# Inverse softmax sums moved from the attention stage to the output stage, and score tiles masked in two halves

**Profile.** One profiled execution on the slowest core, in us unless ns is written; L12 is line 12 of the kernel. 1 busy time (PEld: TensorE's weight loads), 2 busy tenths in 40 slices (PEclk: granted clock), 3 DMA queues, 4 the chain that ended last, 5 costly groups with the idle time before them and its releaser, 6 DMA issues.

```text
span 2430.4 us, 45071 instructions
## 1 busy us (share of the span) xinstructions
PE 2383.0 (98%) x12414; PEld 1650.8 (68%) x12414; DVE 1829.1 (75%) x2707; ACT 1593.3 (66%) x3248; POOL 1463.5 (60%) x1365
## 2 busy tenths in 40 slices
PE   9999999999999999999999999999999999999998
PEld 8878888888888886555555555555555555556887
DVE  5899999996865446777777777777777777776544
ACT  3187787787552556677777777777777777776321
POOL 0077877787640236787777777777777777763000
PEclk9999999999999999999999999999999999999999
DMA  6334433443364446888888888888888888879432
GB/s 232 119 101 120 130 106 110 130 112 112 120 211 135 150 133 199 196 177 194 186 197 182 196 183 202 193 184 197 185 198 183 198 183 200 193 145 244 149 109 65
DMA packets 749053, 398.43 MB, mean 164 GB/s; under 512 B 493265, under 2 KB 696145, under 8 KB 748977
## 3 DMA queue, kind: packets, MB, share of 16 engines
q1 hardware_dynamic: 748976, 397.52, 64.6%
HBM read 183.85 MB, written 96.11 MB: 115 GB/s over the span
## 4 chain that ended last, share of the span: by engine, by line
PE 45%; SPq 33%; issue 10%; DMA 8%; DVE 1%; POOL 1%; ACT 1%; POOLq 0%; ACTq 0%; DVEq 0%
SPq L2192 20%; PE banks L206 12%; PE banks L208 11%; PE banks L207 11%; PE banks L1137 8%; DMA inverse_sums<-p_invT 6%; SPq L2199 3%; SPq L2163 2%; SPq L2210 2%; PE banks L436 2%; SPq L2204 1%; SPq L103 1%; SPq L2140 1%; SPq L2157 1%; SPq L104 1%
## 5 line engine op out<-in xcount | busy, mean ns | idle before, releaser
L1058 DVE TENSOR_SCALAR_CACHE_REDUCE flags<-abs_s,thr 128x1376 bf16<-128x1376 f32 x256 | 403.7, 1643 | 1.1
L2521 DVE TENSOR_TENSOR pT_lo<-banks,pT_hi 128x512 f16<-128x512 f32 (+1 forms) x384 | 257.5, 684 | 157.2 <-ACT pT_hi L2443 157.2
L206 PE MATMUL banks<-k_hi,q_hi 128*128 128x416 f16 (+1 forms) x1024 | 342.9, 335 | 8.9 <-DVE t_min L2482 4.5
L207 PE MATMUL banks<-k_lo,q_hi 128*128 128x416 f16 (+1 forms) x1024 | 341.3, 333 | 0.0
L208 PE MATMUL banks<-k_hi,q_lo 128*128 128x416 f16 (+1 forms) x1024 | 341.1, 333 | 0.0
L2443 ACT CAST pT_hi<-banks 128x512 f16<-128x512 f32 x384 | 215.4, 585 | 161.9 <-PE banks L2586 160.9
L2482 DVE CUSTOM_DVE_ANT_0 p_even<-banks,minus_mask,guard_scalars 128x1664 f32<-128x1664 f32 x128 | 249.2, 1947 | 33.3 <-PE banks L208 33.2
L2482 DVE CUSTOM_DVE_ANT_0 p_odd<-banks,minus_mask,guard_scalars 128x1664 f32<-128x1664 f32 x128 | 249.4, 1948 | 30.3 <-PE banks L208 29.4
L2414 ACT ACTIVATE p_even<-p_even,t_min 128x1601 f32<-128x1601 f32 x128 | 209.3, 1635 | 3.0 <-DVE t_min L2486 2.2
L2414 ACT ACTIVATE p_odd<-p_odd,t_min 128x1601 f32<-128x1601 f32 x128 | 209.2, 1634 | 1.0 <-DVE t_min L2486 0.2
L914 ACT ACTIVATE k_sb<-banks,rstd 128x128 f32<-128x128 f32 x392 | 106.8, 384 | 114.6 <-POOL rstd L810 114.6
(11 more groups left out here) (286 smaller groups left out, 6512.3 us busy)
## 6 DMA issues: line engine op xcount, KB each, us to landing
raw<-keys SPq DMA_DIRECT2D x32, 800.5 KB, 4.5
keys<-kT_sb SPq DMA_DIRECT2D x50, 512.0 KB, 5.0
values<-v_sb SPq DMA_DIRECT2D x50, 512.0 KB, 3.6
raw<-values SPq DMA_DIRECT2D x32, 768.0 KB
queries<-qT_sb SPq DMA_DIRECT2D x64, 256.0 KB, 2.7
raw<-queries SPq DMA_DIRECT2D x32, 512.0 KB, 5.3
r_sb<-query_roots SPq DMA_DIRECT2D x32, 512.0 KB, 6.5
inv_b<-inverse_sums SPq DMA_DIRECT2D x64, 256.0 KB, 3.5
```

Of the source, the lines that this page charges most:

```text
L206: pe.matmul(out, a_hi, b_hi, start=start, stop=False)
L207: pe.matmul(out, a_hi, b_lo, start=False, stop=False)
L1058: bits.done(dve.tensor_scalar(flags[:, tt % 2], abs_s[:, tt], thr[:, tt:tt + 1].bitcast(F32), 0.0, ALU.is_lt, ALU.add, accum_out=out[:, tt ...
L2521: dve.tensor_tensor(pT_lo[r, m % RING], t_bank(m)[r], pT_hi[r, m % RING], ALU.subtract).then_inc(pT_lo_done, 1)
```

**Starting point.**

- time, median of 3: 2427.79 us (2426.63 to 2430.8)
- span of the profiled execution: 2430.4 us
- TensorE matmul busy: 2383.0 us (98%)
- TensorE weight load busy: 1650.8 us (68%)
- VectorE busy: 1829.1 us (75%)
- ScalarE busy: 1593.3 us (66%)
- GpSimd busy: 1463.5 us (60%)
- DMA queue 1, share of 16 engines: 64.6%

**Computes.**

```python
q = (hidden_states @ Wq.T).reshape(bsz, q_len, H, HD).transpose(0, 2, 1, 3)
k = (cross_attention_states @ Wk.T).reshape(bsz, kv_len, KVH, HD).transpose(0, 2, 1, 3)
v = (cross_attention_states @ Wv.T).reshape(bsz, kv_len, KVH, HD).transpose(0, 2, 1, 3)
q = _rmsnorm(q, q_norm_w)
k = jnp.repeat(k, GROUPS, axis=1)
v = jnp.repeat(v, GROUPS, axis=1)
k = _rmsnorm(k, k_norm_w)
scale = 1.0 / np.sqrt(HD)
scores = jnp.einsum('bhqd,bhkd->bhqk', q, k) * scale
scores = scores + attention_mask[:, :, :, :kv_len]
probs = jax.nn.softmax(scores.astype(jnp.float32), axis=-1).astype(q.dtype)
out = jnp.einsum('bhqk,bhkd->bhqd', probs, v)
out = out.transpose(0, 2, 1, 3).reshape(bsz, q_len, H * HD)
return out @ Wo.T
```

**Change tried.** VectorE masks a score tile in two halves of two banks. TensorE signals each half when its products are done, and waits for each half of the tile before to be masked. The two minima are joined in the operation that adds the constant. The inverse sums are still computed and stored to memory in the attention stage, but no longer loaded there: VectorE takes the output bank with a scaling by one number for each partition. In the output stage the inverse sums are loaded, broadcast, for each of the 64 steps, and GpSimd multiplies the loaded tile by them, four steps ahead of the product; ScalarE's split waits for that. The first three such steps are done in the last trip of the attention.

```diff
--- before.py
+++ after.py
@@ -1995,9 +1995,9 @@
     pT_lo = chip.at("pT_lo", [P, RING, QW], 15744, F16)
     halves = [chip.at(f"halves{s}", [P, 2 * DW], 44160 + DW * s, F16) for s in range(2)]
     pT_dma = [chip.at(f"pT_dma{s}", [P, 2 * ND, QW], place, F16) for s, place in enumerate((46976, 16768))]
-    o_sb = chip.at("o_sb", [P, 2, QW], 51456)
-    inv_b = chip.at("inv_b", [P, QW], 50560)
+    o_sb = chip.at("o_sb", [P, 2, QW], 20352)
     t_min = chip.small("t_min", [P, 2 * QT])
+    t_half = chip.small("t_half", [P, 2, 2 * QT])
     p_sum = chip.small("p_sum", [P, 2 * QT])
     p_inv = chip.small("p_inv", [P, 32])
     p_invT = chip.small("p_invT", [P, 32])
@@ -2017,7 +2017,7 @@
     tail_done = sem("p_done_a")
     hi_pool, hi_act, lo_dve, lo_pool = sem("h_done"), sem("hT_hi_done"), sem("hT_lo_done"), sem("hT_done")
     turned = [sem(f"pd_in{s}") for s in range(2)]
-    inv_out, inv_in = sem("x_in0"), sem("x_in1")
+    inv_out = sem("x_in0")
     pT_done, pT_lo_done = sem("pT_done"), sem("pT_lo_done")
     pT_hi_act = sem("pT_hi_act")
     pv_done = sem("pv_done")
@@ -2029,6 +2029,10 @@
     def done_down(n):
 
         return done(TT + n)
+
+    def half_done(n, h):
+
+        return done(2 * n + h)
 
     def turn_landed(n):
 
@@ -2197,11 +2201,6 @@
             wait_apart(sp, inv_done, done(2 * unit(i, u) + 1), sp_passed)
             for r in range(P // 32):
                 sp.dma_start(iS[unit(i, u), :, 32 * r:32 * (r + 1)], p_invT[32 * r:32 * r + QT, :]).then_inc(inv_out, 16)
-
-        def load_inverse(i, u):
-            wait_apart(sp, inv_out, inv_landed(4 * unit(i, u) + 3), sp_passed)
-            wait_apart(sp, o_done, done(unit(i, u) - 1), sp_passed)
-            sp.dma_start(inv_b[:], iS[unit(i, u)].rearrange("j q -> (j q)").partition_broadcast(P)).then_inc(inv_in, 16)
 
         def store_o(i, u):
             wait_apart(sp, o_done, done(unit(i, u)), sp_passed)
@@ -2224,8 +2223,6 @@
                 store_inverse(i, u)
             if pos == 5 and after:
                 turn_halves(sp, i, u + 1, 1)
-            if pos == 6:
-                load_inverse(i, u)
             if last_trip(i) and (u, pos) == (1, 6):
                 sp.wait_ge(kq_lo, done(len(KQ) * ITEMS - 1))
                 sp.wait_ge(v_lo_done, done(V_PARTS * ITEMS - 1))
@@ -2395,7 +2392,7 @@
     def split_kq_hi(act, item, slot, n):
         raw, hi, _ = KQ[n]
         act.wait_ge(*((k_in, landed(item)) if n < 2 else (scaled, done(item))))
-        act.wait_ge(s_done, done(QT * 2 * (item - 1) - 1))
+        act.wait_ge(s_done, half_done(QT * 2 * (item - 1) - 1, 1))
         act.copy(hi[slot], raw).then_inc(kq_hi, 1)
 
     def split_v_hi(act, item, slot, n):
@@ -2478,12 +2475,15 @@
     def subtract_mask(dve, i, u, j):
         n = QT * (u % 2) + j
 
-        wait_apart(dve, s_done, done(tile(i, u, j)), dve_passed)
-        dve.tensor_tensor_reduce(banked(p_sb[u % 2][:, j, 0:KP]), psum[:, 0:SB, 0:SW],
-                                 banked(minus_mask[:, j % 2]), guards.score_scale, 3.4028235e38, ALU.add, ALU.min,
-                                 t_min[:, n:n + 1]).then_inc(t_done, 1)
-        wait_apart(dve, t_done, done(tile(i, u, j)), dve_passed)
-        dve.tensor_scalar(t_min[:, n:n + 1], t_min[:, n:n + 1], TOP, None, ALU.add).then_inc(bias_done, 1)
+        for h in range(2):
+            at = slice(SB // 2 * h, SB // 2 * (h + 1))
+            wait_apart(dve, s_done, half_done(tile(i, u, j), h), dve_passed)
+            dve.tensor_tensor_reduce(banked(p_sb[u % 2][:, j, 0:KP])[:, at], psum[:, at, 0:SW],
+                                     banked(minus_mask[:, j % 2])[:, at], guards.score_scale, 3.4028235e38, ALU.add,
+                                     ALU.min, t_half[:, h, n:n + 1]).then_inc(t_done, 1)
+        wait_apart(dve, t_done, half_done(tile(i, u, j), 1), dve_passed)
+        dve.tensor_scalar(t_min[:, n:n + 1], t_half[:, 0, n:n + 1], t_half[:, 1, n:n + 1], TOP, ALU.min, ALU.add
+                          ).then_inc(bias_done, 1)
 
     TOP = 14 * math.log(2)
 
@@ -2530,11 +2530,9 @@
             dve.transpose(p_invT[:], p_inv[:]).then_inc(inv_done, 1)
 
         def take_o(i, u):
-            dve.wait_ge(inv_in, inv_landed(unit(i, u)))
             dve.wait_ge(o_out[u % 2], landed(BODY * i + u // 2 * 2 - 1))
             wait_apart(dve, pv_done, done(pv_step(i, u, NT - 1)), dve_passed)
-            dve.scalar_tensor_tensor(o_sb[:, u % 2], o_bank(i, u), guards.v_up, inv_b[:], ALU.mult, ALU.mult
-                                     ).then_inc(o_done, 1)
+            dve.tensor_scalar(o_sb[:, u % 2], o_bank(i, u), guards.v_up, None, ALU.mult).then_inc(o_done, 1)
 
         def position(i, u, pos):
             after = exists(i, u + 1)
@@ -2558,12 +2556,14 @@
         slot, q = u // 2 % 2, slice(QW * (u % 2) + P * j, QW * (u % 2) + P * (j + 1))
         if j == 0 and u % 2 == 0:
             pe.wait_ge(kq_lo, done(len(KQ) * (2 * i + u // 2 + 1) - 1))
-        pe.wait_ge(t_done, done(tile(i, u, j) - 1))
         for b in range(SB):
+            if b % 2 == 0:
+                pe.wait_ge(t_done, half_done(tile(i, u, j) - 1, b // 2))
             w = slice(0, SW if b < SB - 1 else LAST)
             last = product(pe, psum[:, b, w], q_hi[slot][:, q], q_lo[slot][:, q],
                            k_hi[slot][:, b, w], k_lo[slot][:, b, w], True, True)
-        last.then_inc(s_done, 1)
+            if b % 2:
+                last.then_inc(s_done, 1)
 
     def early_tensor(pe, s):
         if s == 1:
@@ -2650,7 +2650,12 @@
         eng.wait_ge(chip.sem(f"o_out{s}"), landed(B * H // 2 - 1))
 
 
-def output_and_experts(chip, oS, x1S, WoT, AT, routeT, BwT, out):
+def wait_inverses_stored(eng, chip, units):
+
+    eng.wait_ge(chip.sem("x_in0"), landed(TT + 4 * units - 1))
+
+
+def output_and_experts(chip, oS, iS, x1S, WoT, AT, routeT, BwT, out):
 
 
 
@@ -2664,7 +2669,11 @@
     LEAD = RING - 1
     EARLY = {(-2, 6): 0, (-1, 3): 1, (-1, 6): 2}
     EARLY_LOADS = (2, 6, 10)
+    EARLY_SCALED = {(-2, 4): 0, (-1, 1): 1, (-1, 5): 2}
+    AHEAD_O = LEAD + 2
+    IR = 3
     w_raw = raw[:, 0:WR * 2 * D].rearrange("p (r h n) -> p r h n", r=WR, h=2)
+    inv_b = chip.at("inv_b", [P, IR, W], 50560)
     o_raw = raw[:, WR * 2 * D:WR * 2 * D + OR * W].rearrange("p (r n) -> p r n", r=OR)
     QUAD_AT = (AT_C, AT_C + 8 * D, AT_ABS, AT_ABS + 8 * D, AT_ABS + 16 * D, 25088, 25088 + 8 * D, 25088 + 16 * D)
     w_hi = [chip.at(f"wo_hi{c}", [P, 4, D], QUAD_AT[c], F32R) for c in range(QUADS)]
@@ -2695,6 +2704,8 @@
 
     w_in = [sem(f"wo_in{s}") for s in range(WR)]
     o_in = [sem(f"o_in{s}") for s in range(OR)]
+    inv_in, o_scaled = [sem(f"kvw_in{6 + s}") for s in range(IR)], sem("kvw_hi_done")
+    SCALED_BEFORE = 8 + 2 * PRODUCTS + 2
     x1_in, expert_loaded, consts = [sem(f"x1_in{s}") for s in range(2)], sem("consts_in"), sem("ident_done")
     w_hi_done, w_lo_done = sem("wo_hi_done"), sem("wo_lo_done")
     o_hi_done, o_lo_done = sem("o_hi_done"), sem("o_lo_done")
@@ -2737,6 +2748,15 @@
         t, c = tile(n)
         sp.dma_start(o_raw[:, n % OR], oS[t // 2 * QUADS + c, t % 2]).then_inc(o_in[n % OR], 16)
 
+    def load_inverse(sp, n):
+        t, c = tile(n)
+        if n >= IR:
+            sp.wait_ge(o_scaled, SCALED_BEFORE + n - IR + 1)
+        item = t // 2 * QUADS + c
+        sp.dma_start(inv_b[:, n % IR].rearrange("p (u h q) -> p u h q", u=2, h=2),
+                     iS[2 * item:2 * item + 2].rearrange("u (h t) q -> t u h q", t=2)[t % 2].partition_broadcast(P)
+                     ).then_inc(inv_in[n % IR], 16)
+
     def load_x1(sp, t):
         sp.dma_start(x1_sb[:, t % 2], x1S[t * P:(t + 1) * P, :]).then_inc(x1_in[t % 2], 16)
 
@@ -2746,8 +2766,10 @@
         if (u, pos) in FIRST_AT:
             load_w(sp, FIRST_AT[u, pos])
             load_o(sp, FIRST_AT[u, pos])
+            load_inverse(sp, FIRST_AT[u, pos])
         if (u, pos) == (3, 0):
             load_o(sp, WR)
+            load_inverse(sp, WR)
 
     def load_ahead(sp, n):
         if n + WR < JOINT:
@@ -2756,6 +2778,8 @@
         if n + OR < STEPS:
             if tile(n + OR) == (TT - 2, 0):
                 wait_attention_stored(sp, chip)
+                wait_inverses_stored(sp, chip, 2 * B * G)
+            load_inverse(sp, n + OR)
             sp.wait_ge(o_lo_done, n + 1)
             load_o(sp, n + OR)
 
@@ -2792,18 +2816,26 @@
             pool.tensor_tensor(rstd[:, k, t:t + 1], mv[:, k, t, 1:2], chip.minus_half[:, 0:1], ALU.pow
                                ).then_inc(rstd_done[k], 1)
 
+        scale_o(pool, len(EARLY))
         for n in SLOTS:
+            if len(EARLY) < n + AHEAD_O < STEPS:
+                scale_o(pool, n + AHEAD_O)
             for t in range(TT):
                 if phase(n, t) == SUM:
                     root(0, t)
                 if phase(n, t) == EXPERT:
                     root(1, t)
 
+    def scale_o(pool, n):
+        pool.wait_ge(o_in[n % OR], 16 * (n // OR + 1))
```

(10 more changed lines are left out.)

**After the run.** The edit hardly moved the run time (+0.27%).

| | before | after |
|---|---|---|
| median of 20 executions each | 2428.72 us | 2434.81 us |
| span of the profiled execution | 2430.4 us | 2435.8 us |
| ratio, after to before | | 1.0027, 95% interval 1.0021 to 1.0033 |
| first products of the output stage start at | 2225.1 us | 2199.8 us |
| from there to the start of the last high-by-high product | 189.8 us | 219.2 us |

The kernel became slower by 0.27%, some 6 us. (One of the 20 executions after took 12,370 us; the ratio leaves it out.) In the profiled executions the output stage begins 25.3 us sooner and takes 29.5 us longer (differences are taken before rounding), so two large effects nearly cancel; of the 5.4 us between the spans, 4.2 us is their difference and the rest lies behind the last product.

The account below looks back on a forecast made before the run. The prediction took TensorE to bound the kernel where the change acts, the attention stage. Gains of 15 us, 10 us and a few us summed to about 28 us, with no output-stage cost, giving 2400 us, range 2386 to 2422 us.

Parts of the forecast that it names:

- TensorE's gaps bound the attention stage: Attention stage: TensorE is nearly always busy, so only its own gaps can be won back, about 28 us.
- The gain as a sum of separate waits: Attention stage: 15 us from masked-tile waits, 10 us from output-bank waits, a few us from unexplained gaps; about 28 us.
- the masked tile's 24.2 us: Attention stage: TensorE's weight loads waited 92 times for masked score tiles, 24.2 us in 1,000; half counted as gain.
- the gaps of 17.7 us without a named cause: Attention stage: 28 unexplained gaps of TensorE's weight loads, taken as mostly late output banks; a few us of gain.
- The price of the halves, 0.3 us a tile: VectorE's masking in attention: a second fixed cost of perhaps 0.3 us a tile, 1.2 us a unit.
- That rival: Attention stage: second fixed cost makes VectorE late with transposed probabilities, TensorE waits, about 2440 us; slower given chance 0.07.
- GpSimd's pass stays off the path: Output stage: a GpSimd pass of about 1.55 us in each 2.6 us step should add no time.
- the prediction's 2.6 us: Output stage: the time a step was said to take TensorE, about 2.6 us.

**Why the prediction was wrong.**

**The main cause.** The output stage grew by 29.5 us, from 189.8 to 219.2 us, more than the 25.3 us that the attention stage gained. A hold in the load queue and the added loads of the inverse sums did most of it together. The queue that issues all loads comes, once in each row tile, to the store of a finished output tile and waits there; in one such hold it issued nothing for 7.2 us and then the loads of three steps at once. The kernel before had the same hold (53.5 us in seven waits) and lost nothing to it, as its tiles were needed later. In the new kernel each tile has a load of inverse sums beside it, so six loads left the queue together in place of three, and those three tiles took 5.1 to 6.0 us to land. GpSimd has to scale each tile right after it lands, ahead of its small power operation for the norm, and VectorE's norm stands behind a split of the same tile. So the norm came late, and TensorE waited 16.4 us in six waits for the normed tile. With only that store issued three slots later the stage was 16.5 us shorter and the kernel took 2414.14 us, a ratio of 0.9946 (0.9927 to 0.9965) to the kernel before. With the store left in its place and all but the first three loads of the inverse sums left out, the stage was 20.3 us shorter and the kernel took 2410.62 us (0.9928, interval 0.9911 to 0.9944). Either removal takes most of the cost away, so it is the two together that made the kernel slower.

**TensorE's gaps bound the attention stage: right.** The prediction put the gain at about 28 us, from waits for masked tiles and for the output bank. The stage ended 25.3 us sooner in the profile after, and 26.9 to 33.9 us sooner in four more kernels with the same attention code; read from single executions, these figures are some 3 us high.

**The gain as a sum of separate waits: wrong in its parts.** Half of the masked tile's 24.2 us, or 15 us, was put down to the halves, 10 us and a few more to the output bank. With the halves alone the stage ended 6.5 us sooner and the whole kernel took 2425.76 us (ratio 0.9994, interval 0.9985 to 1.0004), since TensorE then waited 20.8 us in 1,000 for the output bank in place of 8.2. With the move of the inverse sums alone it ended 11.8 us sooner. By the stage's growth less the growth of the median time, the gains ahead of the stage are, as an estimate, 2.5 and 12.4 us apart, and 21 to 27 us in the five kernels with both. So the total came near by luck, through the two parts helping each other, which the sum did not have. The guess that the gaps of 17.7 us without a named cause belong to the late output banks holds: they grew to 33.5 us with the halves alone, where the bank waits grew too, and were gone, like those, with the inverse sums moved.

**The price of the halves, 0.3 us a tile: right.** Two halves took 2 x 1.076 us against 1.95 us, with one more read of 0.08 us: 0.28 us. The danger named for it, turned probabilities that come late, was real but small: TensorE waited 8.8 us in 1,000 for them. That rival's time of 2440 us is near the measured one by luck, as the attention stage gained and the output stage lost.

**GpSimd's pass stays off the path, "with loads two steps further ahead": the step that failed.** The prediction put the output stage's growth at nothing; it was 29.5 us. The duration of the pass was right, 1.41 us, in a step that takes 2.72 us by its twelve products, started 0.227 us apart (the prediction's 2.6 us do not come out of its row, which has the length of records; the slip changes nothing). The lead was not right. The load ring has four places before and after, and its loads are no earlier; only the first use moved, from two steps ahead to four: the slot that has a tile's load in the program of the queue now has its scaling in that of GpSimd. The two steps of slack that had covered the hold of the queue were spent on the pass. The added loads of the inverse sums, 256 KB a step, had no term at all. An estimate by busy time could see neither.

**What the 29.5 us are.** The stage took 219.2 us with the hold and the added loads, 202.8 us without the hold, 198.9 us without the added loads, 196.3 us without both, and 189.8 us before. So on top of the passes the hold alone costs 2.6 us, the loads alone 6.5 us, and their meeting some 14 us more. Leaving the loads out takes away their traffic and also the queue's waits for a free place of the inverse sums, 24.0 us from 2260 to 2420 us; which of these counts is open. The last 6.5 us stay without both, so they belong to the rest of the change: GpSimd's passes, and a wait of VectorE at the start of the stage until the attention's last values are stored. That wait took 6.0 us in the kernel after, and TensorE then waited 2.0 us for the split weights. No run leaves out the passes or this wait, so how the 6.5 us divide is open.

**Part of the cost is clock.** In four stretches of 10 us of the kernel after, from 2250, 2310, 2340 and 2370 us, the granted clock was 0.83, and in each TensorE waited 2.3 to 3.6 us for the normed tile. In the same stage of the kernel before every such stretch has 1.00, and with the store three slots later one has 0.85 and its neighbour 0.98. At 0.17 of 10 us each, the four come to at most 6.8 us and the later store leaves some 1.7, so about 5 of the 16.5 us may be clock: an estimate from these rows. In the 4 us behind one wait the granted clock was 0.67: six of the ten products there started 0.43 us apart in place of 0.23, at the lower of the two levels, 1.2 GHz. Windows of the kernel after (columns: stretch, length, busy us and instructions of PE, PEld, DVE, ACT and POOL, granted clock, DMA share, GB/s):

```profile
2340.00:2344.00 4.00, 0.76 (x4) 0.30 (x2) 2.95 (x3) 1.19 (x2) 3.46 (x3) 1.00 0.70 218
2344.00:2348.00 4.00, 3.99 (x14) 3.24 (x15) 0.55 (x1) 0.59 (x1) 2.67 (x2) 0.67 0.86 233
```

TensorE counts 14 matmuls in the second window; the windows of the kernel before from 2340 to 2352 us have 19 to 21.

**GpSimd's pass also slows VectorE.** The norm into x_sb took 1.21 us on average after and 0.54 us before; the split into o_lo 1.04 and 0.69 us. Without the hold and the added loads they still took 1.27 and 1.06 us. The long ones lie beside a pass, as the 1.48 us norm that starts at 2342.47 us with the pass of 2342.41 us. The Trainium skill, "SBUF — State Buffer", section "SBUF: two separate sides", says that VectorE, in a mode that uses both of its port pairs or with two inputs in SBUF against a GpSimd operation that reads SBUF, and GpSimd take one pair of ports as an exclusive lock: whichever starts first holds it for its whole instruction. If the norm runs in such a mode, it would by that rule wait until the pass ends at 2343.67 us and take 1.20 + 0.54 = 1.74 us, an estimate from these rows; the trace has 1.48 us, so it agrees in kind and not quite in size. How much of the last 6.5 us this is, no run here isolates.

**What to carry to other kernels.**

Before a stage is given one more pass over its loaded tiles, count the slack of a load in steps, from the moment when the queue really issues it to its new first use, and look in the queue for stores that wait for results ahead of later loads. Such a hold cost nothing here until the slack was spent and the loads behind it were doubled, and then 16.5 us. When two waits of one engine stand close together, try the removals together as well as apart: here 6.5 and 11.8 us alone were 25.3 us together, each number from one profiled execution.

**What the runs showed of the hardware.**

Taking the output bank from PSUM takes VectorE 743 ns with one scalar and 750 ns with a second full operand from SBUF: the operand costs 7 ns. A 256 KB tile load took 2.7 us to land before (median, 2260 to 2420 us) and 4.3 us after, with a 256 KB broadcast issued just ahead of each. The broadcast beside it is not enough for that: with the store later, and the loads issued step by step, the tile load took 2.8 us and the broadcast 3.7 us (2260 to 2400 us). Without broadcasts, and with the hold, it took 2.7 us. It was the crowding of both behind the hold that cost, 5.1 to 6.0 us for the three tiles of one hold. A store that is next in a queue and not yet ready delays loads that have nothing to do with it: the queue waited 74.7 us in eight stores of the kernel after, and 31.3 us in two when the store was issued three slots later.
